# Output projections with three unread products ahead in place of eight, weight chunks turned sooner, and a later start of GpSimd's last weight rows

**Profiler page.** The page is one execution under the profiler, slowest core; times in us unless marked ns, Lnnn a source line. Parts: engine busy times, 40 slices in busy tenths (PEclk is TensorE's granted clock), DMA queues, the critical chain, the costliest instruction groups (busy, mean ns, idle before and its releaser), DMA issues.

```text
span 827.3 us, 19346 instructions; the slowest of 8 cores (813.9 to 827.3 us)
## 1 busy us (share of the span) xinstructions
PE 666.2 (81%) x7634; PEld 384.9 (47%) x7634; DVE 604.3 (73%) x1511; ACT 503.9 (61%) x824; POOL 316.3 (38%) x361
## 2 busy tenths in 40 slices
PE   0177889999999899888787667959877877889987
PEld 0153444554444365566543345523545444555654
DVE  6967969999999377788678898797974626552452
ACT  3766768887888745588823475555764354445343
POOL 4848451005703054578527552457722402000000
PEclk9999999999999989999999988888989999685869
DMA  9315855200000241000200102456005113010000
GB/s 211 99 36 162 163 146 98 60 3 2 3 2 2 64 126 32 1 2 2 66 1 9 35 1 79 96 152 160 20 3 125 49 35 78 14 35 1 1 2 14
DMA packets 23450, 45.38 MB, mean 55 GB/s; under 512 B 4140, under 2 KB 15356, under 8 KB 22420
## 3 DMA queue, kind: packets, MB, share of 16 engines
q1 hardware_dynamic: 23360, 44.15, 21.3%
HBM read 37.97 MB, written 6.17 MB: 53 GB/s over the span
## 4 chain that ended last, share of the span: by engine, by line
PE 40%; DVE 28%; ACT 10%; DVEq 7%; issue 6%; POOL 5%; POOLq 3%; DMA 1%; ACTq 0%
PE ps L1737 9%; DVE mx L2489 7%; PE ps L1811 5%; PE ps L1522 4%; PE ps L1899 2%; PE ps L1768 2%; DVEq L2502 2%; DVE arena L2593 2%; PE ps L1555 2%; POOL arena L1129 2%; PE ps L1820 2%; DVEq L2531 2%; PE ps L2140 2%; DVE q L2343 2%; ACT weights L735 1%
## 5 line engine op out<-in xcount | busy, mean ns | idle before, releaser
L2489 DVE TENSOR_REDUCE mx<-ps 128x1 f32<-128x1024 f32 x160 | 191.7, 1215 | 23.2 <-PE ps L1737 21.8
L1344 ACT ACTIVATE work<-ps 128x512 f32<-128x512 f32 x320 | 182.2, 592 | 33.9 <-PE ps L1737 24.9
L1737 PE MATMUL ps<-arena 112*32 112x512 bf16 (+1 forms) x2816 | 181.2, 369 | 13.3 <-DVE mx L2489 8.4
L1811 PE MATMUL ps<-work,values 128*32 128x256 f32 (+2 forms) x1344 | 111.2, 390 | 6.8 <-issue 5.2
L1737 PEld LDWEIGHTS ps<-arena 112*32 112x32 bf16 x2816 | 73.6, 96 | 90.8 <-DVE mx L2489 17.5
L1522 PE MATMUL ps<-ident 128*128 128x512 bf16 x365 | 97.5, 403 | 9.1 <-ACT arena L1445 3.6
L1811 PEld LDWEIGHTS ps<-work,values 128*32 128x32 f32 (+2 forms) x1344 | 43.8, 112 | 36.5 <-issue 7.6
L1148 POOL TENSOR_TENSOR arena<-arena,mx 128x1232 f32<-128x1232 f32 x20 | 44.8, 2242 | 40.6 <-DVEq L2596 39.8
L1522 PEld LDWEIGHTS ps<-ident 128*128 128x128 bf16 x365 | 35.2, 103 | 49.0 <-issue 11.0
L1440 ACT ACTIVATE work<-ps 77x512 f32<-77x512 f32 x80 | 43.4, 588 | 20.6 <-PE ps L1899 20.6
L1362 ACT ACTIVATE arena<-ps 2x512 bf16<-2x512 bf16 (+2 forms) x44 | 30.7, 697 | 40.6 <-PE ps L1768 40.6
(11 more groups left out here) (258 smaller groups left out, 1343.7 us busy)
## 6 DMA issues: line engine op xcount, KB each, us to landing
arena<-in_wrows_dram SPq DMA_DIRECT2D x5, 648.0 KB, 7.3
stk<-in_wrows_dram SPq DMA_DIRECT2D x5, 648.0 KB, 11.1
bias_row<-in_bias_dram SPq DMA_DIRECT2D x2, 1584.0 KB, 11.3
self_stacks_dram<-int_mem SPq DMA_DIRECT2D x14, 216.0 KB
arena<-self_stacks_dram SPq DMA_DIRECT2D x6, 432.0 KB
arena<-in_wctxT_dram SPq DMA_DIRECT2D x2, 1296.0 KB, 8.0
arena<-self_stacks_dram SPq DMA_DIRECT2D x14, 144.0 KB
arena<-self_stacks_dram SPq DMA_DIRECT2D x9, 216.0 KB
```

The source lines that it names most:

```text
L1344: act.activation(probs[0:kn, slot, half * 512:(half + 1) * 512], ps[0:kn, half + 2 * (last and kt % 2), :], ACT.Exp).then_inc(at.exp_done, 1)
L1737: ins = pe.matmul(dst[c:c + 32], weights[:, c:c + 32], moving, start=True, stop=True, skip_group_check=True)
L1811: ins = pe.matmul(ps[32 * q:32 * q + VW, 6, o0:o0 + SQ], value_columns(vals, kn, kt, units[i].block(q)[0]), probs[0:kn, slot, q * SQ:(q + ...
L2489: dve.tensor_reduce(mx[:, j, i, 0:1], src, AX.X, ALU.max).then_inc(at.pass1_free, 1)
```

**Starting point.**

| what | value |
|---|---|
| time, median of 3 | 825.85 us (822.84 to 826.89) |
| time of the profiled execution | 829.27 us |
| span of its slowest core (core 7) | 827.3 us |
| spans of the cores | 813.9 to 827.3 us, mean granted clock 0.923 to 0.941 |
| PE / DVE / ACT / POOL busy | 81% / 73% / 61% / 38% |
| chain that ended last, by engine | PE 40%, DVE 28%, ACT 10% |
| granted clock, 284 to 293 us and 304 to 312 us | 0.69 and 0.80 |
| granted clock, 628 to 640 us and 680 to 690 us | 1.00 and 1.00 |

**Computes.**

```python
def layer(x, cond, mask, ...):                # twice
    q8, s, sm = quant_act(layer_norm(x, ln1_g, ln1_b, 1e-06))
    q, k, v = (quant_linear(q8, s, sm, w, b) for w, b in ((wq1, bq1), (wk1, bk1), (wv1, bv1)))
    a8, sa, sma = quant_act(attn(q, k, v))    # 16 heads of 18
    x = x + quant_linear(a8, sa, sma, wo1, bo1)     # the first output projection
    q8, s, sm = quant_act(layer_norm(x, ln2_g, ln2_b, 1e-05))
    a = attn(quant_linear(q8, s, sm, wq2, bq2), cond @ wk2.T + bk2, cond @ wv2.T + bv2, mask)
    a8, sa, sma = quant_act(a)
    x = x + quant_linear(a8, sa, sma, wo2, bo2)     # the second output projection
    q8, s, sm = quant_act(layer_norm(x, ln3_g, ln3_b, 1e-05))
    h = gelu(quant_linear(q8, s, sm, wfc1, bfc1))   # 1152 wide
    return x + quant_linear(*quant_act(h), wfc2, bfc2)

def quant_act(x):            # per row
    s = max(abs(x)) / 127 + 1e-8
    q = clip(round(x / s), -127, 127)
    return q, s, sum(q)

def quant_linear(q, s, qsum, w, b):      # weights quantised per output row, with a zero point
    sw = (max(w) - min(w)) / 255 + 1e-8
    zw = round(-min(w) / sw) - 128
    qw = clip(round(w / sw) + zw, -128, 127)
    return (q @ qw.T - qsum * zw) * (s * sw) + b
```

**Change tried.** Each output projection ahead of which eight unread products ran now has three. In the second operand of `transpose_q8` some tiles get one to three unread products behind them. In the second layer's second output projection, two weight chunks turn ahead of the unread products and the transposes, two behind the transposes and two in the projection (before: two behind the transposes and four in and after the projection). The twelve unread products there write bank 0 in place of 4. The wait for the turned scales stands ahead of the transposes. GpSimd starts on the last weight rows of the first layer (three rows of 96 x 1152) only when VectorE has the parts of the last unit of the first self-attention.

```diff
@@ -980,6 +980,8 @@
 
                 r0, r1 = ((RA, R1), (R1, R1 + R2))[k]
                 pool.wait_ge(wscale_ff, l * 2 + k + 1)
+                if (l, k) == (0, 1):
+                    pool.wait_ge(at_self.parts_ready, UNITS[0])
                 for r in range(r0, r1):
                     raw = ff_row(l, r)
                     ins = pool.tensor_scalar(raw, raw, wstat[0:KC, 3, r:r + 1], MAGIC, ALU.mult, ALU.add)
@@ -1531,7 +1533,7 @@
                 pe.wait_ge(scale_ready, q_group_base[n] + 1)
                 keep_clock(before_tile, b)
 
-            def transpose_q8(n, scales_after={}):
+            def transpose_q8(n, scales_after={}, unread={}):
 
                 for t in range(q_tiles[n]):
                     pe.wait_ge(q8_tile, q_tile_base[n] + t + 1)
@@ -1543,6 +1545,7 @@
                         ins.then_inc(q8t_psum, 1)
                     if t in scales_after:
                         spread_self_scales(n // 5, scales_after[t])
+                    keep_clock(unread.get(t, 0), 7)
 
                 pe.wait_ge(q8_ready, n + 1)
                 for t in range(q_tiles[n]):
@@ -1658,7 +1661,7 @@
 
             def project_out(n, o0, idx, layer=None, turns=()):
 
-                keep_clock(*((3, 5) if layer is None else (8, 7)))
+                keep_clock(3, 5 if layer is None else 7)
                 pe.wait_ge(q8t_ready, q8t_count(n, -1))
                 turns = list(turns)
                 for t in range(lin_tiles[idx]):
@@ -2011,8 +2014,8 @@
                 for n in range(2):
                     turn_feed_forward(l, n)
                 keep_clock((6, 4)[l], 0)
-                transpose_q8(l * 5 + 1)
                 pe.wait_ge(swt_ready[1], l + 1)
+                transpose_q8(l * 5 + 1, unread=({2: 1, 3: 1, 4: 1, 5: 2, 6: 1, 7: 1}, {0: 1, 1: 3})[l])
                 project_out(l * 5 + 1, O_WO, l * 2, l, range(2, (TURNS, FC1_TURNS)[l]))
                 pe.wait_ge(*copied(l, 3 * NA + (TURNS, FC1_TURNS)[l] - 1))
                 pe.wait_ge(cross_loaded, l * 64 + 64)
@@ -2030,12 +2033,15 @@
                 for b in range(len(q_blocks[l])):
                     turned_queries(l, b)
                 cross_attend(l, unit_base[l], cross_units[l])
-                keep_clock((18, 12)[l], 4)
-                transpose_q8(l * 5 + 3)
                 if l:
                     for n in range(FC1_TURNS, FC1_TURNS + 2):
                         turn_feed_forward(1, n)
-                project_out(l * 5 + 3, O_O2, l * 2 + 1, *((1, range(FC1_TURNS + 2, TURNS)) if l else ()))
+                keep_clock((18, 12)[l], (4, 0)[l])
+                transpose_q8(l * 5 + 3, unread=({}, {0: 1, 1: 3})[l])
+                if l:
+                    for n in range(FC1_TURNS + 2, FC1_TURNS + 4):
+                        turn_feed_forward(1, n)
+                project_out(l * 5 + 3, O_O2, l * 2 + 1, *((1, range(FC1_TURNS + 4, TURNS)) if l else ()))
                 if l:
                     pe.wait_ge(*copied(1, WP - 1))
                     pe.wait_ge(ctx_loaded, 32)
```

**Forecast.** One chain hopping between VectorE, TensorE and ScalarE was taken to set the end where the change acts, with unread products in it wherever they outlast VectorE's copy. 1.3 + 2.2 + 1.2 = 4.7 us gave 821.2 us, between 816 and 827.5.

**Outcome.** The edit saved 0.78% of the run time.

| | before | changed |
|---|---|---|
| time, median of 20 runs each | 827.77 us | 820.97 us |
| ratio of the times | | 0.9922, interval 0.9899 to 0.9944 |
| time of the profiled execution, span of its slowest core | 829.27, 827.3 us | 822.16, 820.2 us |
| spans of the cores in it | 813.9 to 827.3 us | 812.1 to 820.2 us |

The ratio is 0.78% or 6.5 us (0.0078 x 827.77). Ratios and means of cores leave out the runs in which one die was slowed to a lower clock or the time lay far above the kernel's fastest, such as the 863.93 us of the changed kernel.

A forecast was written before the change was run, and what follows sets the result against it.

The forecast's parts named there:

- the sum (4.7 us): Whole kernel: 1.3 us first layer, 2.2 us second layer and 1.2 us weight chunks, giving 821.2 us.
- the term for the weight chunks: Second layer, second projection: two chunks turn ahead of the transposes, so the run of turns and copies shortens by 1.2 us.
- First layer, five products fewer: Ahead of the first layer's projection: three products end at about 292.9 in place of 294.37, giving back about 1.3 us.
- those among the transposes: Unread products among the transposes: they go into gaps in which TensorE waits for VectorE; no gain of their own was booked.
- Second layer, 1.1 us at each projection: Second layer, both projections: five fewer products at 0.22 us each give back 1.1 us at each place, 2.2 us.
- GpSimd's later start: First self-attention, last units: GpSimd's work moves from 260.22 to about 267.8, VectorE's division about 3.5 us later; no cost or gain.
- The way to the other side: TensorE enters projections and context products at its clock's low level; would take back all and end near 831 us; slower 0.09.

**Why the prediction held in its sum and not in each of its steps.**

The forecast was 821.2 us with 0.52 on faster by over 0.5%; the ratio is 0.9922, 6.5 us less. The direction and the size of the sum (4.7 us) held, the way to it in two steps did not. That 820.97 us stands beside 821.2 us is luck: the term for the weight chunks came to nothing, gains that had no term and a loss that had none came in, and the kernel before has a median of 827.77 us over 20 runs, against 825.85 us over the three that the forecast started from.

- **The main cause of the gain is a pair: three unread products in place of eight ahead of the projections, and unread products among the transposes, which keep TensorE's clock at its upper level for more of the time in which it waits for VectorE.** The changed kernel's cores take 814.0 us in the mean, the kernel before 818.3 us. Taking the products among the transposes out of the changed kernel cost 3.4 us (817.4; ratio 0.9980, 0.9954 to 1.0007, against 0.9922, 0.9899 to 0.9944), putting the eight back cost 3.4 us too (817.4), and the three alone, put into the kernel before, made it slower: ratio 1.0093, cores 820.4 us. The three projection stages together, means over the cores of one execution each, tell the same: 27.3 us before, 22.5 us in the changed kernel, 24.5 us in it without the products among the transposes, 26.0 us in it with the eight back, 24.7 us with the three alone in the kernel before. (The means of the cores carry that the changed kernel's runs and the others' were taken at different times.) The weight chunks' places and GpSimd's wait, each taken out singly, left the mean at 813.9 and 814.7 us. Not tested: the pair put into the kernel before with nothing else, and singly the bank of the twelve unread products and the place of the wait for the turned scales. In eight profiled executions the granted clock of the first projection stage is 0.83 or more on all 32 cores of the four kernels with products among the transposes, and 1.00 on nine of them; on the 32 cores of the four kernels without, it is under 0.80 on 25 and 1.00 on none.
- **First layer, five products fewer forecast at 1.3 us: 1.98 us.** The five fewer were sized right: the three products without those among the transposes gave 1.3 to 1.4 us in this stage. The forecast had those among the transposes at nothing, and they gave the other 0.6 us. Before, on core 7, the granted clock was 0.50 at 284 to 286 us and 0.52 at 290 to 292 us, the last transposes took 1.09 us (x8) and the projection began at 294.37. In the changed kernel's slowest core the clock stayed at 1.00, the last transposes took 0.65 us and the three products 0.81 us. The products among the transposes begin at 288 us, so they did not prevent the earlier of the two falls, which three cores of the changed kernel have too. What changed is how long the low level lasted: six of eight cores had a mean clock of 0.71 to 0.74 in this stage before, low for over half of it, and none has under 0.83 in the changed kernel. Four of its cores took 10.0 us and four 10.8 us for the stage, and the mean clock in it rose from 0.76 to 0.86. Without the products among the transposes the first projection tile ran at the low level, 0.93 in place of 0.54 us.
- **Second layer, 1.1 us at each projection: 1.18 and 1.70 us.** Eight products took 1.73 us at the upper level and three take 0.65 us, a difference of 1.08. What is over that is the clock on single cores: before, three of eight took 9.0 us for the second projection where the others took 7.4, with eight products in 2.87 to 3.39 us and a clock of 0.81 in the stage. All eight cores of the changed kernel take 6.31 us. The 1.1 us comes through only with the clock held: three products alone, in the kernel before, gave 0.58 and 0.76 us here.
- **Weight chunks sooner, forecast at 1.2 us: nothing.** This step failed. The forecast read the run of turns and copies of chunks at the end of the second projection as what sets the start of the next step, since the chain stood on it. TensorE's 6.05 us of products for the keys and values of the context, which follow that run, do start 1.2 us sooner, but the transposes behind them also need VectorE's second quantised tile, which comes 2.90 us after the norm's reduction in both kernels; the turned tiles are there 3.28 us after it in both. From the first product of the projection to that reduction it is 6.30 us before and 6.31 us after. With the chunks put back in their old places in the changed kernel, the clock fell within these context products on five of eight cores and the transposes came 1.24 us later in the mean, but the feed-forward behind them ran at a higher clock and took that back; the cores took 813.9 us against 814.0.
- **GpSimd's later start, forecast to gain nothing: 1.10 us where it acts.** This step failed too. The forecast looked only for who waits for GpSimd's result. It did not look at what runs beside it: VectorE's two operations on 128x8 elements took 0.70 and 1.12 us beside GpSimd's 96x1152 operations and 0.18 and 0.18 us without them, and TensorE waits for them. The Trainium skill, "GPSIMD Engine Reference", Key points, says that GpSimd shares its SBUF interfaces with VectorE and lists two SBUF inputs as a case of contention; the second operation has two, and its 1.12 against 0.18 us agrees. Why the first, which has one SBUF input, took 0.70 in place of 0.18 us the runs show only as far as that it stood beside the same work of GpSimd. In the whole time the 1.1 us can't be seen: alone it gave 1.0012 (0.9977 to 1.0047), and without it the changed kernel's cores took 814.7 us. Whether it is given back behind or hidden by the spread of the runs stays open.
- **The way to the other side, low clock in the projections with less unread work ahead:** real, but not in the changed kernel. With the three products alone the first projection took 7.08 in place of 6.67 us, and most of the loss came far behind: two cores of eight took 135.5 us from the last norm to the end in place of about 121 us (the long way, below), at a granted clock of 0.50 in stretches where another core had 0.76 and 0.93. What kept this away from the changed kernel is open. It was not the products among the transposes alone: the changed kernel without them had no such core (at most 125.1 us), while with them one core took 135.5 us when the chunks were put back, and two took 131.6 and 133.1 us when the eight products were.
- **Something is given back.** From the last norm to the end the changed kernel's cores took 122.2 to 124.0 us; before, seven took 121.0 to 121.8 and one 131.5 us. In the changed kernel the clock falls right behind the last norm, on all eight cores. This comes with the new places of the weight chunks: the first nine feed-forward products took 2.38 to 3.09 us on 25 of the 32 cores of the four kernels that have these places, and 1.65 us on all 32 cores of the four kernels that have the old ones. How the places bring it about is not shown; what the traces show is that TensorE, which ran on from the context products into the transposes before, now stands idle 0.67 us between them. The changed kernel's first feed-forward products, core 1:

```profile
698.32 0.81 PE L1524 MATMUL ps<-ident 128*128 128x512 bf16 x3
699.09 3.02 PE L1558 MATMUL ps<-weights,work 96*128 96x384 bf16 x9
```

and in the kernel before, core 7:

```profile
698.32 1.65 PE L1555 MATMUL ps<-weights,work 96*128 96x384 bf16 x9
```

So about 2 us of the typical core's gain goes back there, and the mean gets most of it returned because no core of the profiled execution took the long way. The stretches with a difference sum to -5.96 us; with 0.7 us more at the end and 0.5 us more in each of the first layer's second attention and feed-forward it is -4.3 us. The difference of the means of the cores over all runs is -4.3 us too. The two profiled executions themselves differ by 2.65 us only, since the changed one came 1.4 us later to the first of these stretches, ahead of anything that the change touches; the mean of that point over the cores lies anywhere from 262.9 to 265.5 us in the eight profiled executions. The rest of the 6.5 us is the slowest core, and the other runs of before that it was taken against: beside the experiments' runs of before (825.49 us) 820.97 would be 4.5 us.

**What to carry to other kernels.**

Unread products that hold TensorE's clock belong into the gaps in which it waits anyway, not behind the last wait, where each one delays real work; but take them from there only together with filling the gaps, as the removal alone cost 0.9% here. A step that two chains reach at nearly the same time gains nothing when one of them is shortened: look for the second chain before a gain is booked, and read the stages behind the one that was changed, where the clock can give a gain back. When work of GpSimd is moved, look at what VectorE does beside it on the path, not only at who waits for its result.

**What the runs showed of the hardware.**

- TensorE's unread product of 512 columns takes 0.22 us at a granted clock of 1.00 and 0.43 us at 0.50. The Trainium skill, "TensorE: Matmul & The Clock Gate", in its part on the clock gate, gives the two levels as 2.4 and 1.2 GHz and 215.7 and 426.7 ns from one product of 512 columns to the next; the trace agrees. The same part says that the moment of the change between levels differs from run to run of one kernel; here it differs between the cores of one execution.
- In 64 cores of eight profiled executions the stretch from the last norm to the end takes 120.7 to 125.6 us on 57, at a granted clock of 0.83 to 0.87, and 131.5 to 135.5 us on 7, at 0.74 to 0.77. Since a run stands for its slowest core, a kernel that sends a core the long way more often is slower even when its mean stages are shorter. What decides which way a core takes was not found.
- An operation of 128x8 elements on VectorE with two inputs in SBUF took 6 times as long (1.12 against 0.18 us) beside an elementwise operation of GpSimd on 96x1152 elements, and one with a single input 4 times (0.70 against 0.18 us).
